# Sampling weights in PSUM, and narrow matrix products placed on parts of TensorE's columns

### What is the reference?

```python
x = x + _L0_conv_ref(_gn(x), ...)   # linear attention in chunks of 1024 pixels
x = x + _L1_conv_ref(_gn(x), ...)   # per-channel offsets, bilinear sampling, 3x3 convolution
x = x + _L2_conv_ref(_gn(x), ...)   # 3x3 convolution with the channel sum (by FFT)
x = x + _L3_conv_ref(_gn(x), ...)   # deformable 3x3 convolution

def _L3_conv_ref(x, weight, bias, cm_weight, cm_bias):
    sim = _similarity(x)            # cosine of each pixel with its 8 neighbours
    om = _conv3x3(jnp.concatenate([x, sim], axis=1), cm_weight, cm_bias)   # 27 planes
    o1, o2, m = jnp.split(om, 3, axis=1)
    offset, mask = jnp.concatenate([o1, o2], axis=1), jax.nn.sigmoid(m)
    # for each pixel and each of 9 taps: four corners, weighted, times the mask,
    # then a product with the 64 x 64 x 9 weight
    return _deform_conv(x, offset, mask, weight, bias)
```

### What was edited?

The weights of a group (144 numbers per pixel) are copied once into a bank of PSUM, outside the attention chunks, and the multiply takes them from there. The two halves of the projection alternate on the two column halves. The cosine sums go to four groups of 32 columns. The convolution for offsets and masks takes two tiles of four rows at a time, one on each half of the columns; its loads, its bias step and its transposes work on such pairs. What was in that PSUM bank (a maximum) moves to another, with a wait.

```diff
-        sel = sb("sel", [128, 5, 10])
+        sel = sb("sel", [128, 2, 4])
-        wcm = sb("wcm", [128, KK, 54])
-        wcs = sb("wcs", [128, 3, 54])
+        wcm = sb("wcm", [128, KK, 64])
+        wcs = sb("wcs", [128, 3, 64])
...
-                        sp.dma_start(dotd[:, bass.ds((j * 2 + e) * ROWS + 2, ROWS), 2:2 + HW], rows(cs[e])).then_inc(cos_put[e], 16)
+                        for i in range(3):
+                            planes = dotd[4 * i:4 * i + 4] if i < 2 else dotd[8:10]
+                            of = cs[e][i:128:32] if i < 2 else cs[e][2:4]
+                            sp.dma_start(planes[:, bass.ds((j * 2 + e) * ROWS + 2, ROWS), 2:2 + HW], rows(of)).then_inc(cos_put[e], 16)
...
-                    for u in range(4):
-                        load_cosines(h * 4 + u, u % 2)
-                        if sample and u == 1:
+                    for u in range(2):
+                        load_cosines(h * 2 + u, u)
+                        if sample and u == 0:
...
+                    in_sbuf = metas[:].rearrange("p e m -> p (e m)")
+                    if from_psum:
+                        if s == 0:
+                            ch.own(ch.after().tensor_copy(ps[:, 4, 0:WTS], in_sbuf[:, bass.ds(slot * META + STEPS * KK, WTS)]))
+                        w = ps[:, 4, s * 4 * KK:(s + 1) * 4 * KK]
+                    else:
+                        w = in_sbuf[:, bass.ds(slot * META + (STEPS * KK + s * 4 * KK), 4 * KK)]
...
-                    steps_of(c, slot, (0,))
+                    steps_of(c, slot, (0,), True, False)
...
-                        ch.own(ch.after().tensor_reduce(mxrow, ps[0:1, 4, 0:128], AX.X, ALU.max))
+                        ch.named(ch.after().tensor_reduce(mxrow, ps[0:1, 3, 0:128], AX.X, ALU.max), max_read, t + 1)
...
-                    nc.scalar.copy(cs[e], ps[0:10, e, 0:RN]).then_inc(cos_cp, 1)
+                    nc.scalar.copy(cs[e], ps[:, e, 0:RN]).then_inc(cos_cp, 1)
...
-                    for u in range(per):
-                        biased(h * per + (u + 1), (u + 1) % 2)
-                        kept(h * per + u, u % 2)
-                        steps_of(h + G_OFFSETS, (u,))
+                    for u in range(2):
+                        biased(h * 2 + (u + 1), 1 - u)
+                        kept(h * 2 + u, u)
+                        steps_of(h + G_OFFSETS, (2 * u, 2 * u + 1))
...
-                def project(i):
+                def project():
 
                     for k in range(5):
-                        mm = pe.matmul(ps[64 * i:64 * i + 64, 7, 0:GN], w3[:, k, :], VT[:, i, k, :], start=k == 0, stop=k == 4,
-                                       tile_position=(0, 64 * i))
-                    mm.then_inc(proj_done, 1)
+                        for i in range(2):
+                            mm = pe.matmul(ps[64 * i:64 * i + 64, 7, 0:GN], w3[:, k, :], VT[:, i, k, :], start=k == 0, stop=k == 4,
+                                           tile_position=(0, 64 * i))
+                    mm.then_inc(proj_done, 2)
...
-                            mm = pe.matmul(ps[0:10, e, 0:RN], sel[:, k, :], pr[e][:, k, :], start=k == 0, stop=k == 4)
+                            q = k % 4
+                            mm = pe.matmul(ps[32 * q:32 * q + 4, e, 0:RN], sel[:, k // 4, :], pr[e][:, k, :], start=k < 4, stop=k > 0,
+                                           tile_position=(0, 32 * q))
...
-                def offsets_and_mask(t, e, loads):
-                    pe.wait_ge(om_cp, t + 1)
+                def offsets_and_mask(q, e, loads):
+                    pe.wait_ge(om_cp, q + 1)
                     for k in range(KK):
-                        pe.matmul(ps[0:54, e, 0:RN], wcm[:, k, :], conv_rhs(pad1_2, 1, t * ROWS, k // 3 - 1, k % 3 - 1),
-                                  start=k == 0, stop=False)
+                        for h in range(2):
+                            pe.matmul(ps[64 * h:64 * h + 64, e, 0:RN], wcm[:, k, :],
+                                      conv_rhs(pad1_2, 1, q * (2 * ROWS) + h * ROWS, k // 3 - 1, k % 3 - 1),
+                                      start=k == 0, stop=False, tile_position=(0, 64 * h))
```

More of the change, by code:

```diff
@@ L22 @@
 RT = HW // ROWS
+PAIRS = RT // 2
 RN = ROWS * HW
@@ L33 @@
 META = 4 * (KK + 4 * KK)
+WTS = STEPS * 4 * KK
 TAB_W = HW + 3
@@ L236, in build @@
         pr = [T[:, (2 + 5 * i) * RN:(7 + 5 * i) * RN].rearrange("p (k n) -> p k n", k=5) for i in range(2)]
-        cs = [T[0:10, (12 + i) * RN:(13 + i) * RN] for i in range(2)]
-        dots = T[0:PIECES, 6000:6000 + 8 * CUT]
+        cs = [T[:, (12 + i) * RN:(13 + i) * RN] for i in range(2)]
+        dots = T[0:PIECES, 8000:8000 + 8 * CUT]
         M = TILES // PARTS * 2 * KK
@@ L286, in setup @@
             tab4 = table.rearrange("(b h w) c -> b h w c", b=4, h=TAB_H)
-            stores = []
+            stores = [(bcm_sb[64 * h + 27 * i:64 * h + 27 * i + 27, :], bcm.rearrange("(c o) -> c o", o=1))
+                      for h in range(2) for i in range(2)]
             for b in (2, 3):
@@ L364, in _ @@
                     chain = Chain(v, dve_own)
+                    chain.own(chain.after().memset(bcm_sb[:, :], 0.0))
                     chain.named(chain.after().memset(zero[:, :], 0.0), setup_v, 1)
@@ L382, in _ @@
                         for k in range(4):
-                            chain.own(chain.after().memset(sel[64 * i:64 * i + 64, k, 4 * i + k:4 * i + k + 1], 1.0))
-                        chain.own(chain.after().memset(sel[64 * i:64 * i + 64, 4, 8 + i:9 + i], 1.0))
+                            if k < 2:
+                                chain.own(chain.after().memset(sel[64 * i:64 * i + 64, k, 2 * k + i:2 * k + i + 1], 1.0))
                     v.wait_ge(setup_pool, POOL_OPS)
@@ L556, in _, with load_cosines @@
                 sp.wait_ge(cst_zeroed, 1)
-                def load_cosines(t, e):
-                    sp.wait_ge(om_mm, t + 1)
-                    r0 = t * ROWS
+                def load_cosines(q, e):
+                    sp.wait_ge(om_mm, q + 1)
+                    r0 = q * (2 * ROWS)
                     run = cst[e][0:24].rearrange("p h w -> p (h w)").shape[1]
@@ L684, in finish, with steps_of @@
                               group_added, g + 2)
-                def steps_of(g, slot, steps, sum_on_pe=True):
+                def steps_of(g, slot, steps, sum_on_pe=True, from_psum=True):
                     if sample:
@@ L759, in chunk @@
                             ch.named(ins, at_cp, c + 1)
[L760 removed]
+                    steps_of(c, slot, (3,), True, False)
                     if not last:
@@ L1182, in _, with biased, kept @@
                 nc.scalar.activation(norm2, norm2, ACT.Sqrt).then_inc(norm_root, 1)
[L1184 to L1191, removed]
+                def biased(q, e):
+                    act.wait_ge(om_mm, q + 3)
+                    act.wait_ge(om_tr, q + 1)
+                    nc.scalar.activation(omt[e], ps[:, e, 0:RN], ACT.Identity, bias=bcm_sb[:, :]).then_inc(om_cp, 1)
+                def kept(q, e):
+                    act.wait_ge(om_tr, q + 3)
+                    nc.scalar.copy(omT[:, bass.ds(q * 6, 6), :].rearrange("p (h a) j -> p h a j", h=2),
+                                   ps[:, 2 + e, 0:3 * 128].rearrange("p (a h j) -> p h a j", a=3, h=2)[:, :, :, 0:54]).then_inc(om_tcp, 1)
                 def mask(h):
@@ L1197, in _ @@
                 mk = coordinate_slots[5]
-                per = RT // PARTS
-                assert per == STEPS
+                assert PAIRS // PARTS == 2 and STEPS == 4
                 biased(0, 0)
                 with act.Fori(0, PARTS - 1) as h:
-                    for u in range(per):
-                        biased(h * per + (u + 1), (u + 1) % 2)
-                        kept(h * per + u, u % 2)
-                        steps_of(h + G_OFFSETS, (u,))
+                    for u in range(2):
+                        biased(h * 2 + (u + 1), 1 - u)
+                        kept(h * 2 + u, u)
+                        steps_of(h + G_OFFSETS, (2 * u, 2 * u + 1))
                     mask(h)
[L1207 to L1212, removed]
+                for u in range(2):
+                    if u == 0:
+                        biased(PAIRS - 1, 1)
+                    kept(PAIRS - 2 + u, u)
+                    steps_of(GROUPS - 1, (2 * u, 2 * u + 1))
                 mask(PARTS - 1)
@@ L1244, in turn @@
                         pe.wait_ge(group_added, g + 1)
-                        for i in range(2):
-                            pe.wait_ge(vt_copied, g * STEPS + (s + 1 + i))
-                            project(i)
+                        pe.wait_ge(vt_copied, g * STEPS + (s + 2))
+                        project()
                 def steps_of(g, steps, sum_on_pe=True):
@@ L1326, in offset_tile @@
                                 pe.wait_ge(off_read, t + 2)
+                            if at == 3:
+                                pe.wait_ge(max_read, t + 1)
```

(25 more changed lines are left out.)

41 lines of the change are left out of this document (19 added, 22 removed).

### What did one profiled run look like?

How to read it: one execution, slowest core, us unless ns; L and a number is a source line. 1 busy time by engine, 2 the same in 40 slices (tenths; PEclk the granted TensorE clock), 3 DMA queues, 4 the chain that set the end, 5 groups by cost and what they waited for, 6 DMA issues and landing times. The chain is left out here.

```text
span 10829.4 us, 96520 instructions
## 1 busy us (share of the span) xinstructions
PE 6533.5 (60%) x28566; PEld 4142.2 (38%) x28566; DVE 6286.3 (58%) x7106; ACT 2177.3 (20%) x3684; POOL 6277.5 (58%) x5206
## 2 busy tenths in 40 slices
PE   4544896767766676767766776767766761111121
PEld 3322435545543235645543235645543231111111
DVE  5799324479964444479964444479964443333333
ACT  2332221122311211222211311222311310000000
POOL 0000005667767365767767366667766367777777
PEclk8776898888888887878887888878887885555555
DMA  2000013222232333322233333222232333333333
GB/s 63 18 0 17 28 39 102 83 91 79 77 95 87 104 91 104 92 88 77 77 96 88 104 96 99 87 87 77 77 97 88 106 94 96 98 97 96 98 96 90
DMA packets 447224, 888.36 MB, mean 82 GB/s; under 512 B 119848, under 2 KB 269694, under 8 KB 444028
## 3 DMA queue, kind: packets, MB, share of 16 engines
q0 software_dynamic: 248832, 679.81, 21.5%
q1 hardware_dynamic: 194812, 131.49, 4.2%
q10 hardware_dynamic: 3456, 75.50, 1.7%
HBM read 764.88 MB, written 121.53 MB: 82 GB/s over the span
## 5 line engine op out<-in xcount | busy, mean ns | idle before, releaser
L611 POOL DMA_INDIRECT gathered_corners<-gather_table,metas x5184 | 6269.2, 1209 | 4528.7 <-issue 3142.5
L670 DVE TENSOR_TENSOR gathered_corners<-gathered_corners,metas 128x2304 f32<-128x2304 f32 x324 | 829.1, 2559 | 1631.3 <-DMA gathered_corners<-gather_table,metas 1513.6
L1238 PE MATMUL ps<-ident,weighted_corners 128*128 128x128 f32 (+1 forms) x10080 | 1463.0, 310 | 433.9 <-DVE weighted_corners L668 365.6
L1241 PE MATMUL ps<-ident,sampled 128*128 128x128 f32 (+1 forms) x1620 | 378.7, 389 | 2192.3 <-DVE sampled L675 2174.5
L1238 PEld LDWEIGHTS ps<-ident,weighted_corners 128*128 128x128 f32 (+1 forms) x10080 | 1375.6, 212 | 601.7 <-issue 457.6
L1039 ACT COPY sampled_by_channel<-ps 128x512 f32<-128x512 f32 x576 | 337.8, 586 | 5094.8 <-PE ps L1241 2941.3
L1312 PE MATMUL ps<-region,woff 128*128 (+1 forms) x3456 | 1183.0, 499 | 23.6 <-ACT region L1024 23.6
L1241 PEld LDWEIGHTS ps<-ident,sampled 128*128 128x128 f32 (+1 forms) x1620 | 252.1, 188 | 2332.4 <-issue 2240.4
L839 DVE TENSOR_TENSOR work<-work 128x768 f32<-128x768 f32 x960 | 889.3, 954 | 17.8 <-ACT work L1102 11.1
L1312 PEld LDWEIGHTS ps<-region,woff 128*128 128x128 f32 x3456 | 654.8, 192 | 500.3 <-issue 50.5
L668 DVE TENSOR_TENSOR weighted_corners<-gathered_corners,metas 128x2304 f32<-128x2304 f32 x252 | 644.8, 2559 | 205.1 <-remote 93.5
(11 more groups left out here) (207 smaller groups left out, 7113.2 us busy)
## 6 DMA issues: line engine op xcount, KB each, us to landing
gathered_corners<-gather_table,metas POOLq DMA_INDIRECT x5184
x_after_layer<-region ACTq DMA_DIRECT2D x8, 4608.0 KB, 12.3
gather_table<-tabst SPq DMA_DIRECT2D x192, 192.0 KB, 2.5
region<-in_x_dram ACTq DMA_DIRECT2D x12, 1536.0 KB
region<-x_after_layer ACTq DMA_DIRECT2D x4, 4608.0 KB, 16.2
res<-x_after_layer SPq DMA_DIRECT2D x144, 128.0 KB
out_dram<-ob SPq DMA_DIRECT2D x144, 128.0 KB
indices_and_weights<-region SPq DMA_DIRECT2D x24, 540.0 KB, 4.6
```

The source lines that it names most:

```text
L611: pool.indirect_dma_start(out=G[:, s % NG, k, :], out_offset=None, in_=table, in_offset=bass.IndirectOffsetOnAxis(ap=idx[:, s * KK + k:s * ...
L670: ch.own(ch.after().tensor_tensor(Gs, Gs, w.unsqueeze(2).to_broadcast([128, 4 * KK, C]), ALU.mult))
L1238: mm = pe.matmul(out_m, W[:, q, 128 * m:min(128 * m + 128, KK * C)], ident[:, :], start=q == 0, stop=q == 3)
L1241: mm = pe.transpose(out_m, V[:, s % 2, 128 * m:min(128 * m + 128, KK * C)], ident[:, :])
```

### What were the times without the change?

| | before |
|---|---|
| median of 3 runs | 10847.5 us (10808.59 to 10853.02) |
| profiled execution, its own time | 10831.28 us |
| its span | 10829.4 us |
| TensorE (PE) busy | 6533.5 us, 60% |
| VectorE (DVE) busy | 6286.3 us, 58% |
| GpSimd (POOL) busy | 6277.5 us, 58% |
| ScalarE (ACT) busy | 2177.3 us, 20% |
| DMA | 888.36 MB, mean 82 GB/s |
| granted clock of TensorE, mean | 0.781 |

### What was expected?

Took GpSimd's gathers to bound the last stage and parts of the middle stages, TensorE the cosine sums and first offsets convolution; 180+135+98+92+135 = 640 us off 10,847, about 10,210; forecast 10,230 us, range 10,070 to 10,440.

### Did it help?

New time over old: 1.0419, so slower.

The kernel became slower: 11306.39 us (median of 8 runs, 11282.41 to 11317.0) against 10850.26 us for the kernel before (8 runs, 10808.59 to 10879.95). The ratio is 1.0419 [1.0401, 1.0438]. The profiled execution's span is 11316.6 us, the mean granted clock of TensorE 0.736.

The account below looks back on a forecast made before the run.

Parts of the forecast that it names:

- The price of a stalled gather: Gather inside VectorE's multiply: 2.62 to 0.95 us with weights in PSUM, part returning at the adds, 1.25 us a step gained.
- The step that failed: Where gathers set the pace, 1.25 us less a step: 180 us in the last stage, 45 in each middle stage.
- The prediction's way to the other side: Column parts run one after the other, gathers stall at the adds, stores and copies lengthen stages: 10,910 us; slower, chance 0.02.
- Column parts on stretches where TensorE alone is the limit: First offsets convolution 238 to about 140 us, 98 saved once; cosine sums 95 to about 72, 23 in each of four stages.
- Column parts in the middle stages: Convolution for offsets and masks in three middle stages: 359 to some 315 us, 45 us saved in each, 135 us.

### Why was the prediction wrong?

The change was forecast to take the kernel from 10,847 to 10,230 us. It took 11306.39 us, 1.0419 [1.0401, 1.0438] times the kernel before. The forecast sum had two parts, and they went different ways: with the column parts alone (weights left in SBUF) the kernel took 10618.49 us, 0.9792 [0.9741, 0.9843]; with the weights in PSUM alone 1.058 [1.0548, 1.0612] times the kernel before on the same chip.

**The main cause.** Sampling weights in PSUM let GpSimd's gathers run almost without a break (0.4 us a step where 1.8 us were lost before), and in such a run TensorE's signal that a piece of work is done comes late, in the last stage only after the gathers have stopped. There the output addition begins 14.8 us after the last product of a group's projection has begun, before the change 0.7 us. The signal comes some 4.5 us after the last gather, and they stop only when the free buffers run out, 12 us before they can go on. So a group takes 58.1 us instead of 52.1: 6 us times 36 groups is 216 us, near what the last stage lost: it went from 1916 to 2116 us. In the middle stages the same happens to other signals, of the offsets convolution and of transposes: in one group three of them came together, 29 to 35 us after the work had begun and 4.6 us after the last gather, and the groups there take about 70 us instead of 53.

Four comparisons tie it to the gathers. With the weights in SBUF and all else as changed, the wait in the last stage is 0.9 us. With the PSUM weights and nothing else it is 14.8 us. With the whole change and GpSimd made to wait for the projection before the second step of each group, it is 3.1 us and the kernel takes 0.9815 [0.9786, 0.9845] of the time before. And in the changed kernel itself it is 0.74 us in the very last group, behind which nothing is gathered. The form of the signal makes no difference: with two signals of one for one signal of two the changed kernel took 1.042 times the kernel before, and the kernel before with one signal of two 1.0018. Nor is it TensorE's clock: the mean granted clock was 0.763 with the PSUM weights alone, which is slower than before, and 0.758 with the column parts alone, which is faster.

**The price of a stalled gather: right.** The prediction said that the gather inside the multiply would fall from 2.62 to 0.95 us and that part would come back at the adds, for 1.25 us a step. It did: 0.95 us, with 1.34 us for the gather that meets the adds, and steps 11.65 us apart where they had been 13.0, while the gathers ran. The Trainium skill, "SBUF — State Buffer", section "Who interferes with whom", says that a VectorE instruction with at most one SBUF input, outside its two-port modes, doesn't contend with GpSimd, and that one with two SBUF inputs contends with a GpSimd instruction that reads SBUF; the trace agrees with both halves in these durations.

**The step that failed: a gather shorter by 1.25 us a step was booked as 1.25 us less for the step, wherever the gathers set the pace.** This took the stall of each step out of the sum (180 us in the last stage, 45 in each middle one, 315 in all) and left the rest of the group as it was. But the stalls were nearly the only breaks in the stream of gathers. Without them a group's end waits for a signal that comes only behind the gathers. Stage by stage the PSUM weights cost 185, 158, 168 and 205 us (the changed kernel's profile against the one with column parts alone) instead of giving 45, 45, 45 and 180 (the first interval runs from the start to the end of the first pair's sampling, the last is the last stage). The size of the step was right even so, as far as an estimate can tell: with GpSimd made to wait for each projection a group of the last stage takes 51.9 us, and GpSimd stands still for 4.75 us of them; 47.1 us are left, and 52.1 less four times 1.25 is 47.1.

**What the trace of the kernel before could show.** It has late signals already, in the middle stages. From its convolution for offsets and masks:

```profile
8661.74 0.37 PE L1241 MATMUL ps<-ident,sampled 128*64 128x128 f32 x1 [0.38 <-issue]
8675.39 0.95 POOL L611 DMA_INDIRECT gathered_corners<-gather_table,metas  x1 [0.30 <-issue]
8679.52 0.29 ACT L1191 COPY work<-ps 128x162 f32 x1 [5.15 <-remote]
8679.71 0.59 ACT L1039 COPY sampled_by_channel<-ps 128x512 f32<-128x512 f32 x1
```

The last transpose of a step begins at 8661.74, and ScalarE copies the result (L1039) only at 8679.71. The trace records the transposes' signal at 8679.47, 3.1 us after the end of the last of 14 gathers that came 1.25 us apart. Of the projection's signals that the trace has recorded (237 of 288) 23 come more than 2 us after their product has begun, by up to 13.8 us, all in the three middle stages. The prediction rests on rows of the last stage and of an attention chunk and on totals of stretches, and none of them has a signal of TensorE in it. In the interpolation, where the gathers come 1.74 us apart in the median, and in the last stage of before the signal comes 0.4 us after the last product has begun. The prediction's way to the other side (column parts one after the other, stalls at the adds, longer copies, 10,910 us) had a price that was too small and a cause that didn't occur.

**Column parts on stretches where TensorE alone is the limit: right.** The first offsets convolution was forecast at about 140 us from 238 and takes 143. The cosine sums were forecast at 72 from 95 us and take 78; ten of their products take 1.45 us where they took 3.39, so the rest is ScalarE's and the waits'. The Trainium skill, "TensorE: Matmul & The Clock Gate", Part 3 on packing small matmuls, states 2.38 times the speed for three column tiles; the trace agrees in kind, 3.39 over 1.45 being 2.3 with four groups of columns in float32.

**Column parts in the middle stages: wrong.** The convolution between the sampled groups was forecast at 315 us from 359. With the column parts alone it takes 352. TensorE's busy time in it fell from 269 to 161 us as meant, but the six groups of sampling in the stretch take some 53 us each, about 317 us, and the convolution lies beside them. So the column parts gave 217 us in all where 98 + 92 + 135 = 325 were forecast. In the changed kernel the same stretch takes 434 us, since most of its groups take about 70 us.

**What stays open.** The time at which TensorE's products end is modelled in the trace, so it can't be told whether the last product itself ends late or only its signal. The Trainium skill, "Perfetto Trace Analysis", says so too: in its section on the TensorE instruction the reported end is an estimate, and the semaphore update is pushed when PSUM acknowledges all bytes. Beside running gathers some products begin late as well: the five transposes around 6471.56 in the changed kernel begin 0.7 to 1.4 us apart, the idle time before them put down to "issue" (a wait for nothing that the profile shows), where the five take 1.32 us in all in the last stage. No run here shows in which path the work or its signal is held up, nor whether it is the issuing of the gathers on GpSimd or their transfers that does it. The transposes of the last stage are signalled on time (begun at 9907.65, ScalarE's copy of them at 9909.01), but they come right after the gather that was held at the adds.

And how much of a break is enough isn't known. A pause at that moment isn't needed: in the last stage of before the signal came while gathers ran 1.25 us apart, some 7 to 9 us after the end of the last one that the multiply had held, so what counts must reach further back. There one stall of about 1.7 us in each of a group's four steps suffices; in the middle stages of before it didn't always. One of 2.2 us a group, from an idle VectorE operation on two SBUF inputs ahead of each output addition, freed only every second group (44.4 us, the others 64.9), namely those whose gathers had stood still for some 12 us at their start; and three small operations after each gather, which break the gathers now and then, shortened the wait unevenly (0.68 to 11.6 us).

### What carries over to other kernels?

When a stall of one engine by another is taken out, ask what else happened during that stall: here the stalls had kept the gathers from running in one piece, and without them TensorE's signals came late and the engine that ran faster ended by waiting longer (GpSimd for VectorE's sums in the last stage: 436.3 us, before 42.7). After such a change look at the period of the loop and at the waits put down to "remote" or to an engine that has long been done, not at the mean duration of the instruction that was cured. Such waits can stand in the trace of before already, in another stage than the one that the change is for. And time the parts of a combined change one by one, each against the kernel before on the same chip: here one part alone gave 0.9792 and the other alone 1.058.

### What did the runs show of the hardware that was not expected?

- Indirect gathers issued by GpSimd 1.25 us apart with next to no break hold back the signal of a TensorE projection of 20 products by some 14 us, until 3.9 to 4.7 us after the last gather (changed kernel 4.5, PSUM weights alone 4.7, gathers made to wait 3.9). It isn't the projection's signal alone: in the middle stages those of a convolution and of transposes came 29 to 35 us after their last product had begun, 4.6 us after the last gather, and in the kernel before that of transposes 17.7 us after, 3.1 us after the last gather.
- A wait added to GpSimd before the second step of each group made the changed kernel faster: 0.9815 of the kernel before instead of 1.0419.
- A memset of 128 x 1 after each gather costs nothing: it takes 0.11 us inside the gap of 0.30 us that lies between two gathers anyway, and their pace stays at 1.251 us. With three, the kernel took 10783.44 us against 11278.38 with one.
- One VectorE operation with two SBUF inputs a group, 2.56 us long, holds one gather for 3.15 us and makes the groups alternate: 44.4 and 64.9 us.
